# Moving full attention's context and norm from GpSimd to VectorE, and the shared expert's additions from the tile loop to its start

## The chip, the cores and the metric

The kernel runs on one core of one Trainium2 chip. The metric is the device time of one execution in microseconds, the median of three: 2552.65 us before the change (2549.75 to 2552.87). TensorE (PE) does matmuls, VectorE (DVE), ScalarE (ACT) and GpSimd (POOL) the elementwise work, SyncE (SP) issues most transfers. PEld is TensorE's weight load. Each engine runs its own instructions in the order in which they are written and waits on semaphores for the others.

## The reference

The network takes 16 sequences of 256 tokens, 128 features each (4096 tokens), and computes, in this order:

```
x = x + diff_attention(layernorm(x));   x = x + gelu_experts(layernorm(x))      # A1, F1
x = x + causal_attention(layernorm(x)); x = x + gelu_experts(layernorm(x))      # A2, F2
x = x + single_head_attention(layernorm(x))                                     # A3
x = x + full_block(layernorm(x))                                                # A4, F3
x = x + recurrence(layernorm(x))                                                # RI, RR, RM
x = x + full_block(layernorm(x))                                                # A5, F4
```

`full_block(X)` adds a 16-head attention without mask on `rmsnorm(X)` (so two norms stand in a row: the layernorm and the rmsnorm), and then an expert layer on `rmsnorm(X)`. Both expert layers send each token to 2 of 8 experts and add a shared expert that sees all tokens:

```
gelu layer:    x + mlp(x) + sum over 2 experts of w_e * (gelu(x @ ew1[e] + eb1[e]) @ ew2[e] + eb2[e])
               mlp(x) = gelu(x @ sh_w1 + sh_b1) @ sh_w2 + sh_b2
swiglu layer:  X + swiglu(h2) + sum over 2 experts of w_e * (silu(h2 @ e_gate[e]) * (h2 @ e_up[e])) @ e_down[e]
```

The x inside the gelu layer is already normalized, so its result is the outer x, plus the normalized x, plus the shared expert with its bias, plus the routed experts.

## The kernel before

X (the running sum) stays in SBUF. The stages A1, F1, A2, F2, A3, A4, F3, RI, RR, RM, A5, F4 follow one another, with a barrier between them. Two kinds of stage are touched.

**Attention stages** (A4 and A5 are the full ones). A sequence b has four head groups g; step n = 4b + g of every engine works on several groups at once, in an order written out by hand. In one step PE computes two halves of scores (L1662, with their transposed copies L1670 for the exponential), weighs V (L1697), transposes the maxima (L1712) and projects the next sequence. DVE reduces each half of the scores to its maxima, `top` (L1437), which frees the score bank for PE's next half; `with_max` (L1445) folds the maxima into Q. ACT takes exp (L1239) of each half, which frees the bank of the transposed scores, copies the weighed values out (L1243) and turns them into O (L1250). Once per sequence, around g = 1, the sums of the previous sequence are inverted (`reciprocals`, L1449, DVE) and O times the inverse is the context: `context(k)`. ACT may write the next sequence's O (L1250 at g = 1) only when the context has been computed (`ctx_ready`). `norm(b)` is the layernorm of a sequence two ahead, which ACT's `second_norm` (L1290) turns into the rmsnorm. In A4 and A5 both `context` (L1142) and `norm` (L1137) are POOL's; in A2 (the causal stage) both are DVE's (L1477, L1369). From the fifth sequence on, DVE also does the routing of the expert layer that follows, in pieces between the tops; one piece is L212, which adds counts in bf16.

**Expert stages** (F1 and F2 gelu, F3 and F4 swiglu). A stage starts with the shared expert over blocks of 512 tokens: blocks 0 to 5 (EARLY = 6) ahead of the expert tiles, blocks 6 and 7 after them. Per block PE does `shared_first` (L683, 8 matmuls) and `shared_second` (L703), ACT or ACT and DVE (`shared_hidden`, L466) the activation, and DVE adds the result to X (`add_result`, L479). In the gelu layer two more additions per block go to X, the normalized x (L469) and the bias (L473): `base_rows` and `base_bias`. Between these DVE computes the routing of the last 8 row tiles and then a table: which row of the buffer and which expert each of 71 tiles of 128 rows takes (L522 to L542, ends with `tab_ready`), then a mask for the padded rows (L547 to L551). POOL meanwhile sends the last rows to the buffer in DRAM.

Then the tile loop. SP loads the rows of tile k (L329); it may load tile k (k >= 3) only when tile k - 3 has been transposed and its row numbers have been read (`idx_ready`, `numbers`, L562 on DVE). `fetch(k)` (L589, DVE) copies the expert's weights, after it has loaded the expert's number into a register. PE transposes the rows (`tile_turn`, L730), does `tile_first` (L740) and `tile_second` (L752); DVE writes the result to SBUF (L579 or L581), POOL sends it to DRAM (L370). The weights of the two chosen experts come from a chain of small operations (L608 to L621), which in the swiglu layer goes to ACT and back in its middle.

In the gelu layer the additions of x and bias for block n - 1 stand in `shared_part(n)`, and those of blocks 6 and 7 inside the tile loop (`later(k)`, k = 8, 10, 12 and 14); two memsets of Y's padding (F1 only) stand at k = 20 and 22.

Of the kernel before, what the change touches and what calls it, by code (L numbers as in the profile page):

```python
# [14 lines left out]
P = 128  # L15
D = 128
# [212 lines left out]
def sparse_expert_stage(nc, tag, kind, G, w):  # L229
# [81 lines left out]

    base_added = sem("base_added")

    with st.block() as block:
        @block.sync
        def _(sp):
# [22 lines left out]
            for q in range(4):  # L339
                if q == 0:  # L340
                    for r in range(RING):
                        sp.wait_ge(back[r], NBACK * ((NTILE + RING - 1 - r) // RING))
                    sp.wait_ge(sh_added, EARLY)
                    if gelu:
                        sp.wait_ge(base_added, 2 * NBLK)
# [103 lines left out]
        def _(dve):  # L449
# [64 lines left out]
            if not gelu:  # L514
                shared_part(1)
# [10 lines left out]
            ch(dve.tensor_tensor(stE[:, :], endE[:, :], cE[:, :], ALU.subtract))  # L526
            dve.tensor_tensor(ge[:, :, :], kb(C["kidx"][:, :]), eb(endE[:, :]), ALU.is_ge)
# [5 lines left out]
            if not gelu:  # L533
                shared_part(2)
# [56 lines left out]
            def later(k):  # L591
# [2009 lines left out]
```

## Time and profile before

| what | value |
|---|---|
| median of three runs | 2552.65 us (2549.75 to 2552.87) |
| the profiled execution | 2552.87 us, its span 2551.2 us |
| busy: PE, DVE, ACT, POOL | 87%, 68%, 63%, 49% of the span |
| granted TensorE clock, mean | 0.946 |
| A4 (scores to the last context) | about 1335 to 1623 us of the span |
| A5 | about 2065 to 2351 us |
| shared blocks before the tiles: F1, F2, F3, F4 | about 463 to 517, 1014 to 1069, 1626 to 1670, 2355 to 2400 us |

The difference between the execution's time and its span, 1.7 us, lies around the program and is not touched. A busy share is an average over stages with different limits; each stage is read by itself.

### The profile page before, as it was taken

Reading aid. Unit: us, or ns where it says so; the run is one execution under the profiler, and the core shown is the slowest. Engines: PE = TensorE matmul, PEld = TensorE weight load, DVE = VectorE, ACT = ScalarE, POOL = GpSimd, SP = SyncE. Lnnn points to the kernel's source line nnn. Section 1 sums busy time; section 2 is a strip of 40 time slices with the busy share of each in tenths; the row PEclk is TensorE's granted clock in tenths of the full one; section 3 lists DMA queues with packets and bytes.
Section 4 is the critical chain, followed back from the end, with each engine's and each line's share of the span. In section 5 each row is a group of like instructions: output and inputs, shape, how many; then the busy total and the mean of one; then the engine's idle time right before and its main releaser. Section 6 shows DMA issues by size and latency. Waiting matters only on the chain. (4 is left out here: it accounts for less than half of the span.)

```text
span 2551.2 us, 59915 instructions
## 1 busy us (share of the span) xinstructions
PE 2226.8 (87%) x19192; PEld 1631.1 (64%) x19192; DVE 1734.4 (68%) x4747; ACT 1598.0 (63%) x3559; POOL 1251.7 (49%) x1743
## 2 busy tenths in 40 slices
PE   5999999799789887999779888899676788887996
PEld 3666666599556665799666555589333455555795
DVE  5677777444578786544667888666777667886666
ACT  3666666377566665577548888544465268887344
POOL 3456666445234555455123566557433334665563
PEclk9999999899799999999879999899788979999998
DMA  8000000322300001222200000223300000000225
GB/s 312 30 5 12 13 12 12 100 61 71 85 2 5 16 16 47 83 70 63 70 5 2 8 18 18 73 71 83 77 1 7 1 5 2 17 18 31 87 82 136
DMA packets 133603, 116.54 MB, mean 46 GB/s; under 512 B 22903, under 2 KB 119685, under 8 KB 131264
## 3 DMA queue, kind: packets, MB, share of 16 engines
q1 hardware_dynamic: 116032, 78.17, 10.5%
q0 software_dynamic: 17280, 34.65, 4.1%
q8 instruction: 163, 2.67, 0.4%
q14 instruction: 128, 1.05, 0.1%
HBM read 58.22 MB, written 56.36 MB: 45 GB/s over the span
## 5 line engine op out<-in xcount | busy, mean ns | idle before, releaser
L1239 ACT ACTIVATE A_Pm<-A_t 128x768 f32<-128x768 f32 (+1 forms) x512 | 468.7, 915 | 154.5 <-PE A_t L1670 150.3
L370 POOL DMA_INDIRECT ybuf<-F_yo,F_idx x284 | 315.9, 1112 | 241.4 <-DVE F_yo L579 145.3
L1437 DVE TENSOR_REDUCE A_padm<-A_s 128x4 f32<-128x1024 f32 x264 | 322.5, 1222 | 64.9 <-PE A_s L1662 63.4
L224 POOL DMA_INDIRECT xbuf<-xs,dst x256 | 269.9, 1054 | 105.8 <-issue 60.4
L1118 POOL TENSOR_SCALAR_AFFINE_SELECT A_Pm<-A_Pm 128x512 f32<-128x512 f32 x256 | 167.6, 655 | 292.9 <-ACT A_Pm L1239 291.3
L740 PE MATMUL F_hb<-F_xT,F_wt 128*128 128x128 f32 x2272 | 306.0, 278 | 0.7 <-issue 0.2
L1697 PE MATMUL A_ot<-A_Pm,A_V 128*32 128x256 f32 (+3 forms) x3640 | 295.5, 389 | 11.0 <-POOL A_Pm L1118 10.0
L1670 PE MATMUL A_t<-A_Q,A_K 32*128 32x256 f32 (+1 forms) x2560 | 304.3, 331 | 0.0
L740 PEld LDWEIGHTS F_hb<-F_xT,F_wt 128*128 128x128 f32 x2272 | 275.6, 191 | 6.8 <-issue 2.0
L1662 PE MATMUL A_s<-A_K,A_Q 32*128 32x256 f32 (+1 forms) x1584 | 202.1, 332 | 58.5 <-DVE A_padm L1437 40.8
L752 PE MATMUL F_out<-F_WA,F_g 128*128 x1704 | 245.5, 280 | 6.1 <-DVE F_g L570 3.0
L752 PEld LDWEIGHTS F_out<-F_WA,F_g 128*128 128x128 f32 x1704 | 212.4, 191 | 9.5 <-issue 7.8
L1662 PEld LDWEIGHTS A_s<-A_K,A_Q 32*128 32x128 f32 x1584 | 122.6, 187 | 144.5 <-DVE A_padm L1437 70.9
L589 DVE COPY F_wt<-F_WA 128x644 f32 (+1 forms) x284 | 130.9, 462 | 121.7 <-DVE F_yo L579 72.2
L1670 PEld LDWEIGHTS A_t<-A_Q,A_K 32*128 32x128 f32 x2560 | 202.0, 184 | 6.2
L1697 PEld LDWEIGHTS A_ot<-A_Pm,A_V 128*32 128x32 f32 (+1 forms) x3640 | 114.0, 113 | 121.4 <-issue 49.1
L426 ACT ACTIVATE F_g<-F_hb,F_wt 128x128 f32<-128x128 f32 x568 | 162.0, 368 | 33.1 <-PE F_hb L740 33.0
L1435 DVE TENSOR_REDUCE A_padm<-A_s 128x2 f32<-128x512 f32 x264 | 179.7, 681 | 0.0
L1434 DVE TENSOR_REDUCE A_padm<-A_s 128x2 f32<-128x256 f32 x264 | 111.5, 422 | 82.2 <-PE A_s L1662 80.9
L1243 ACT ACTIVATE A_OT<-A_ot 128x256 f32<-128x256 f32 (+1 forms) x260 | 113.9, 438 | 80.3 <-PE A_ot L1697 80.3
L1705 PE MATMUL A_ot<-ident,A_OT 128*128 128x128 f32 x650 | 128.6, 296 | 2.2 <-ACT A_OT L1243 2.2
L1445 DVE TENSOR_TENSOR A_Q<-A_Q,A_mt 128x256 fp32r<-128x256 f32 (+1 forms) x260 | 107.8, 415 | 31.3 <-PE A_mt L1712 19.8
(428 smaller groups left out, 4983.1 us busy)
## 6 DMA issues: line engine op xcount, KB each, us to landing
F_xr<-xbuf SPq DMA_DIRECT2D x284, 68.0 KB, 1.8
xbuf<-A_zero SPq DMA_DIRECT2D x16, 1088.0 KB, 17.6
xs<-ybuf SPq DMA_DIRECT2D x32, 512.0 KB, 6.9
ybuf<-F_yo,F_idx POOLq DMA_INDIRECT x284
xbuf<-xs,dst POOLq DMA_INDIRECT x256, 2.4
F_WA<-in_L_ffn_ew SPq DMA_DIRECT2D x2, 2048.0 KB, 9.1
F_WA<-in_L_ffn_ew SPq DMA_DIRECT2D x16, 256.0 KB, 5.6
F_WA<-in_L_ffn_e_gate SPq DMA_DIRECT2D x2, 1024.0 KB, 5.6
```

Of the source, the lines that this page charges most:

```text
L224: pool.indirect_dma_start(out=G["XBUF"][:, :], out_offset=bass.IndirectOffsetOnAxis(ap=G["dst"][:, t, c:c + 1], axis=0), in_=G["xs"][c][:, ...
L370: pool.indirect_dma_start(out=YBUF[:, :], out_offset=bass.IndirectOffsetOnAxis(ap=idx[n][:, h:h + 1], axis=0), in_=yo[r][:, h, :], in_offs ...
L426: last = act.activation(g[q][:, c, :], hb[2 * q + c // 2][:, c % 2 * TILE:(c % 2 + 1) * TILE], ACT.Gelu_apprx_tanh, bias=b1[r][:, c:c + 1])
L740: pe.matmul(hb[2 * q + c // 2][:, c % 2 * TILE:(c % 2 + 1) * TILE], w1[r][:, c * P:(c + 1) * P], xT[q][:, 0:TILE], start=True, stop=True). ...
L752: last = pe.matmul(outb[:, h * D:(h + 1) * D], g[q][:, c, h * P:(h + 1) * P], w2[:, bass.ds(e, 1), c, :].rearrange("p a d -> p (a d)"), st ...
L1118: pool.affine_select(out=keep, in_=keep, compare_op=ALU.is_ge, fill=0.0, base=0, pattern=[[0, 2], [0, 2], [1, P]], channel_multiplier=-1). ...
L1239: act.activation(Pm[r][:, j:j + 2, :], tbank[:, :].rearrange("p (j k) -> p j k", j=2)[:, :, 0:PW], ACT.Exp, scale=SCALE).then_inc(t_free, 1)
L1435: last = dve.reduce_max(tops[:, 1, :], two[:, :, P:PW], AX)
L1437: last = dve.reduce_max(tops.rearrange("p t j -> p j t"), sbank[:, :].rearrange("p (j t k) -> p j t k", j=2, t=TPS), AX)
L1662: last = pe.matmul(sbank[:, k * 512 + o:k * 512 + o + nk], QS[q][r, c + t * P:c + (t + 1) * P], KS[q][r, c:c + nk], start=not masked, stop ...
L1670: last = pe.matmul(tbank[:, k * 512 + keys(t).start:k * 512 + keys(t).stop], K1[q][r, c + t * P:c + (t + 1) * P], Q2[g % 2][r, q0:SEQ], st ...
L1697: last = pe.matmul(obank[h * VG:(h + 1) * VG, 0:NS * SEQ].rearrange("p (s q) -> p s q", s=NS)[:, :, q0:], V[q][:, s, g * QUAD // NS + h, : ...
```

## The change

It does two things.

1. In the full attention stages `context` and `norm` go from POOL to DVE, both at the place g = 1, second half, behind the second `top`, where the causal stage has them. The waits that POOL's part needed (`xhat_ready` ahead of `stat`) go.
2. In the expert stages `shared_part(1)` and `(2)` now stand ahead of the table's computation, `(3)` and `(4)` inside it, `(5)` behind `tab_ready`, `(6)` behind the mask; the waits of a shared part now hold the table up. In the gelu layer the additions of x and bias (`add_base`) stand directly ahead of the result's addition of the same block, with a wait after each; those of blocks 6 and 7, and the memsets of the padding, stand ahead of `fetch(0)` and no longer in the loop. `fetch(0)` and `fetch(1)` stand behind all that. `numbers(0)` moves behind the whole chain of the weights, and PE's first `tile_second` waits for the addition of block 5 (before: of block 4).

```diff
+            def add_base(b, step, n):
+                dve.tensor_tensor(XB[:, b + 1, :, :], XB[:, b + 1, :, :], xs[0][:, b * TPB:(b + 1) * TPB, 0:D], ALU.add).then_inc(step, 1)
+                dve.wait_ge(step, n + 1)
+                dve.tensor_tensor(XB[:, b + 1, :, :], XB[:, b + 1, :, :], b2[:, :].unsqueeze(1).to_broadcast([P, TPB, D]), ALU.add).then_inc(step, 1)
+                dve.wait_ge(step, n + 2)
...
-            if not gelu:
-                shared_part(1)
+            shared_part(1)
+            shared_part(2)
...
             ch(dve.tensor_tensor(stE[:, :], endE[:, :], cE[:, :], ALU.subtract))
+            shared_part(3)
...
-            if not gelu:
-                shared_part(2)
+            shared_part(4)
...
             dve.memset(spare[:, :], 0.0).then_inc(tab_ready, 1)
-            if gelu:
-                shared_part(1)
-                shared_part(2)
-            shared_part(3)
+            shared_part(5)
...
-            shared_part(4)
-            dve.wait_ge(experts_in, NEXP)
             if gelu:
+                dve.wait_ge(experts_in, NEXP)
                 dve.tensor_copy(WA[:, :, 512:516], be1[:, :, :]).then_inc(biases_set, 1)
+            for n in range(6, EARLY + 1):
+                shared_part(n)
+            if gelu:
+                for b in range(EARLY, NBLK):
+                    add_base(b, base_added, 2 * (b - EARLY))
...
+            if "pads" in w:
+                dve.memset(G["Y"][:, 0:PAD, :], 0.0)
+                dve.memset(G["Y"][:, NT - PAD:NT, :], 0.0)
...
             fetch(0)
             fetch(1)
-            shared_part(5)
+            shared_part(EARLY + 1)
             ch = Chain(dve, w_step, 0)
...
-            numbers(0)
             ch(dve.tensor_scalar(S[:, :], den[:, :], 1.0, None, ALU.add))
             ch(dve.reciprocal(W0[:, :], S[:, :]))
             ch(dve.tensor_tensor(W1_[:, :], e2[:, :], W0[:, :], ALU.mult))
             assert ch.n == W_STEPS
-            shared_part(EARLY + 1)
+            numbers(0)
             for k in range(NTILE):
...
-                later(k)
...
                 if k >= 1:
                     pe.wait_ge(y_ready, k)
                 else:
-                    pe.wait_ge(sh_added, EARLY - 1)
+                    pe.wait_ge(sh_added, EARLY * SHADD)
...
-                        if g == 0 and full:
-                            if b > 0:
-                                add_context(b - 1)
-                            norm(b + 2)
+                        if g == 0 and full and b > 0:
+                            add_context(b - 1)
                         elif g == 1:
                             next_root(b)
-                            if full:
-                                context(b)
...
             def stat(b):
-                if full and b > 2:
-                    dve.wait_ge(xhat_ready, b)
...
                 steps = {(0, 1): (next_stat,), (1, 0): (reciprocals,), (1, 1): (context, norm), (2, 1): (stat,)}
                 if full:
-                    steps = {(1, 0): (reciprocals,), (2, 1): (stat,)}
+                    del steps[0, 1]
```

DVE in A4, at g = 1 of a sequence with routing (A_padm: maxima, A_rec: inverses, A_ctx: context, Y here: the normalized sequence). Before:

```order
L1449 RECIPROCAL A_rec<-A_O 128x32
L195 TENSOR_REDUCE A_Msum<-A_Mb 128x8
L210 TENSOR_TENSOR A_prod<-A_oh,A_qv 128x64
L212 TENSOR_TENSOR Mrun<-Mrun,A_Msum 128x8
L1437 TENSOR_REDUCE A_padm<-A_s 128x2x2 x2
L1445 TENSOR_TENSOR A_Q_1<-A_Q_1,A_mt 128x256
```

The same place now:

```order
L1424 RECIPROCAL A_rec<-A_O 128x32
L195 TENSOR_REDUCE A_Msum<-A_Mb 128x8
L210 TENSOR_TENSOR A_prod<-A_oh,A_qv 128x64
L212 TENSOR_TENSOR Mrun<-Mrun,A_Msum 128x8
L1412 TENSOR_REDUCE A_padm<-A_s 128x2x2
L1452 TENSOR_TENSOR A_ctx<-A_O,A_rec 128x256
L1344 TENSOR_SCALAR Y<-X,A_mv,A_rs 128x128 x2
L1412 TENSOR_REDUCE A_padm<-A_s 128x2x2
L1420 TENSOR_TENSOR A_Q_1<-A_Q_1,A_mt 128x256
```

Three instructions now stand between two tops that stood back to back.

DVE in F1, from the addition of a block's result to the first copy of expert weights (F_WA: all experts' weights, F_wt: one expert's; TENSOR_LOAD is the load of the expert's number). Before:

```order
L479 TENSOR_TENSOR X<-X,F_out 128x512
L555 COPY F_WA<-gelu_be 128x8x4
L585 TENSOR_LOAD F_tab
L585 ISA x2
L589 ISA
L589 COPY F_wt<-F_WA 128x644
```

The same stretch now (here F_out is the result of block 4, before of block 2):

```order
L478 TENSOR_TENSOR X<-X,F_out 128x512
L471 TENSOR_TENSOR X<-X,xs 128x512
L473 TENSOR_TENSOR X<-X,gelu_b 128x512
L471 TENSOR_TENSOR X<-X,xs 128x512
L473 TENSOR_TENSOR X<-X,gelu_b 128x512
L594 MEMSET Y 128x512
L595 MEMSET Y 128x512
L587 TENSOR_LOAD F_tab
L587 ISA x2
L591 ISA
L591 COPY F_wt<-F_WA 128x644
```

The first weights are now fetched behind the result of block 4, the four additions for blocks 6 and 7 and the memsets.

DVE in F3, around the start of the table (F_gs: hidden values of the shared expert, F_cmp to F_stE: the table's first four operations). Before:

```order
L220 CAST dst<-F_dstf 128x16
L466 TENSOR_TENSOR F_gs<-F_ss,F_hb 128x512 x2
L522 TENSOR_TENSOR F_cmp<-F_nE,thr 128x256
L524 TENSOR_REDUCE F_cE<-F_cmp 128x8
L525 SCALAR_TENSOR_TENSOR F_endE<-e_one,F_cE 128x8
L526 TENSOR_TENSOR F_stE<-F_endE,F_cE 128x8
L527 TENSOR_TENSOR F_ge<-kidx,F_endE 128x584
```

The same place now:

```order
L220 CAST dst<-F_dstf 128x16
L468 TENSOR_TENSOR F_gs<-F_ss,F_hb 128x512 x4
L478 TENSOR_TENSOR X<-X,F_out 128x512
L523 TENSOR_TENSOR F_cmp<-F_nE,thr 128x256
L525 TENSOR_REDUCE F_cE<-F_cmp 128x8
L526 SCALAR_TENSOR_TENSOR F_endE<-e_one,F_cE 128x8
L527 TENSOR_TENSOR F_stE<-F_endE,F_cE 128x8
L468 TENSOR_TENSOR F_gs<-F_ss,F_hb 128x512 x2
L478 TENSOR_TENSOR X<-X,F_pos 128x512
L529 TENSOR_TENSOR F_ge<-kidx,F_endE 128x584
```

The table now starts behind block 2's hidden values and block 0's result, and its second part behind those of blocks 3 and 1.

## Rows read from the trace of the kernel before

**Rows 1.** Waits, 1345 to 1600 us (A4): us in total, times, longest.

```profile
PEld A_s L1662 <- DVE A_padm L1437: 30.3, 66, 1.0
```

**Rows 2.** Timeline of A4, g = 1 and 2, no routing piece between: start, duration, [idle before].

```profile
1447.05 1.23 DVE L1437 TENSOR_REDUCE A_padm<-A_s 128x4 f32<-128x1024 f32 x1 [0.40 <-PE A_s L1662]
...
1448.01 0.22 ACT L1250 ACTIVATE A_O<-A_ot 128x72 f32<-128x72 f32 x1
...
1448.37 0.38 PE L1662 MATMUL A_s<-A_K,A_Q 32*128 32x256 f32 x2
...
1448.91 1.23 DVE L1437 TENSOR_REDUCE A_padm<-A_s 128x4 f32<-128x1024 f32 x1 [0.64 <-PE A_s L1662]
1449.09 1.02 ACT L1239 ACTIVATE A_Pm<-A_t 128x1024 f32<-128x1024 f32 x1
...
1450.26 0.39 PE L1662 MATMUL A_s<-A_K,A_Q 32*128 32x256 f32 x2
...
1450.95 1.22 DVE L1437 TENSOR_REDUCE A_padm<-A_s 128x4 f32<-128x1024 f32 x1
```

**Rows 3.** Timeline of A2, the same place, with context and norm on DVE.

```profile
859.99 0.41 DVE L1477 TENSOR_TENSOR A_ctx<-A_O,A_rec 128x256 f32<-128x256 f32 x1
860.33 0.91 DVE L1369 TENSOR_SCALAR A_xn<-X,A_mv,A_rs 128x128 f32<-128x128 f32 x2
860.50 0.23 ACT L1250 ACTIVATE A_O<-A_ot 128x72 f32<-128x72 f32 x1 [0.59 <-DVE A_ctx L1477]
```

**Rows 4.** Timeline of A4, g = 1 with a routing piece; last row: A2.

```profile
1464.69 0.72 POOL L1142 TENSOR_TENSOR A_ctx<-A_O,A_rec 128x256 f32<-128x256 f32 x1 [3.07 <-DVE A_rec L1449]
...
1464.83 0.59 DVE L212 TENSOR_TENSOR Mrun<-Mrun,A_Msum 128x8 bf16<-128x8 bf16 x1
...
1465.35 1.21 DVE L1437 TENSOR_REDUCE A_padm<-A_s 128x4 f32<-128x1024 f32 x1
...
1467.25 1.02 ACT L1239 ACTIVATE A_Pm<-A_t 128x1024 f32<-128x1024 f32 x1 [0.25 <-PE A_t L1670]
...
878.29 0.16 DVE L212 TENSOR_TENSOR Mrun<-Mrun,A_Msum 128x8 bf16<-128x8 bf16 x1
```

**Rows 5.** Timeline of F1: shared block 4, numbers(0), turn of tile 3.

```profile
510.35 3.73 PE L703 MATMUL F_out<-gelu_ws,F_gs 128*128 128x128 f32 x32
...
515.73 0.15 DVE L562 TENSOR_TENSOR F_idx<-F_xr,F_inv 128x1 uint32<-128x1 f32 x1
...
522.43 0.27 PE L730 MATMUL F_xt<-ident,F_xr 128*128 128x128 f32 x1
```

**Rows 6.** Groups by line: forms xcount | busy us, mean ns | idle before, releaser.

```profile
L473 DVE TENSOR_TENSOR X<-X,gelu_b 128x512 f32<-128x512 f32 x16 | 11.0, 690 | 0.4
L579 DVE TENSOR_TENSOR F_yo<-F_out,F_wt 128x128 f32<-128x128 f32 x142 | 41.3, 291 | 77.7 <-PE F_out L752 77.4
L589 DVE COPY F_wt<-F_WA 128x644 f32 (+1 forms) x284 | 130.9, 462 | 121.7 <-DVE F_yo L579 72.2
```

**Rows 7.** One line's summary: the padding's memset; the row loads' landing.

```profile
L597 DVE MEMSET Y<- x1: 485/485/485, 560.0 to 560.0; 128x512 f32 x1
...
DMA to landing us min/median/max: 1.7/1.8/3.6
```

**Rows 8.** Timeline of F4: hidden values of block 4, weight chain, turn of tile 3.

```profile
2392.40 1.28 DVE L466 TENSOR_TENSOR F_gs<-F_ss,F_hb 128x512 f32<-128x512 f32 x2 [2.00 <-ACT F_ss L396]
...
2398.46 0.19 DVE L614 SCALAR_TENSOR_TENSOR d<-F_e,F_den 128x32 f32<-128x32 f32 x1
...
2405.16 0.27 PE L730 MATMUL F_xt<-ident,F_xr 128*128 128x128 f32 x1
```

**Rows 9.** Stretches: length, each engine's busy us (instructions), granted clock, DMA share, GB/s.

```profile
2382.88:2390.43 7.55, 7.55 (x33) 4.41 (x33) 7.22 (x16) 1.66 (x3) 5.72 (x7) 1.00 0.15 48
1799.80:1802.80 3.00, 0.01 (x1) 0.00 (x0) 2.55 (x6) 2.04 (x8) 0.00 (x0) 0.85 1.18 303
1334.80:1342.80 8.00, 8.00 (x70) 4.90 (x70) 4.07 (x4) 5.36 (x12) 4.51 (x10) 0.61 0.00 1
```

More of the change, by code:

```diff
@@ L310, in fetch_results @@
         eng.dma_start(xs[c][:, q * 8:(q + 1) * 8, 0:D], src).then_inc(returned[q], 16)
+    SHADD = 3 if gelu else 1
     base_added = sem("base_added")
+    BASE = 2 * (NBLK - EARLY) if gelu else 0
     with st.block() as block:
@@ L342, in _ @@
                         sp.wait_ge(back[r], NBACK * ((NTILE + RING - 1 - r) // RING))
-                    sp.wait_ge(sh_added, EARLY)
+                    sp.wait_ge(sh_added, EARLY * SHADD)
                     if gelu:
-                        sp.wait_ge(base_added, 2 * NBLK)
+                        sp.wait_ge(base_added, BASE)
                 for c in range(2):
@@ L483, in shared_part @@
                     shared_hidden(n)
-                if gelu and 1 <= n <= EARLY:
-                    base_rows(n - 1)
-                    base_bias(n - 1)
                 if n >= 2:
-                    add_result(n - 2)
+                    add_shared(n - 2)
             norm_late()
@@ L589, in fetch @@
                 dve.tensor_copy(wt[r][:, :], WA[:, bass.ds(e, 1), 0:WF].rearrange("p a c -> p (a c)")).then_inc(weights_ready, 1)
-            def later(k):
-                if gelu and k % 4 == 0 and EARLY <= k // 4 + EARLY - 2 < NBLK:
-                    base_rows(k // 4 + EARLY - 2)
-                elif gelu and k % 4 == 2 and EARLY <= k // 4 + EARLY - 2 < NBLK:
-                    base_bias(k // 4 + EARLY - 2)
-                elif "pads" in w and k == 20:
-                    dve.memset(G["Y"][:, 0:PAD, :], 0.0)
-                elif "pads" in w and k == 22:
-                    dve.memset(G["Y"][:, NT - PAD:NT, :], 0.0)
+            if "pads" in w:
+                dve.memset(G["Y"][:, 0:PAD, :], 0.0)
+                dve.memset(G["Y"][:, NT - PAD:NT, :], 0.0)
+            dve.wait_ge(experts_in, NEXP)
             if gelu:
                 dve.wait_ge(biases_set, 1)
+            dve.wait_ge(tab_ready, 1)
             fetch(0)
             fetch(1)
-            shared_part(5)
+            shared_part(EARLY + 1)
             ch = Chain(dve, w_step, 0)
@@ L641, in _ @@
                 if q == 3:
-                    dve.wait_ge(sh_added, NBLK)
+                    dve.wait_ge(sh_added, EARLY * SHADD + NBLK - EARLY)
                 for t in range(q * 8, (q + 1) * 8):
@@ L694, in shared_second @@
                 elif n >= EARLY:
-                    pe.wait_ge(sh_added, EARLY)
+                    pe.wait_ge(sh_added, EARLY * SHADD)
                 elif n > 1:
-                    pe.wait_ge(sh_added, n - 1)
+                    pe.wait_ge(sh_added, (n - 1) * SHADD)
                 elif n == 1:
@@ L748, in tile_second @@
                 else:
-                    pe.wait_ge(sh_added, EARLY - 1)
+                    pe.wait_ge(sh_added, EARLY * SHADD)
                 for h in range(HT):
@@ L1132, in add_context @@
                 pool.tensor_tensor(XS[:, b + S0 - 1, :, :], XS[:, b + S0 - 1, :, :], YS[:, b + S0 - 1, :, :], ALU.add)
-            def norm(b):
-                pool.wait_ge(rstd_ready, b + 1)
-                for t in range(TPS):
-                    last = pool.tensor_scalar(YS[:, b + S0, t, :], XS[:, b + S0, t, :], mv[:, t, 0:1], rs[:, t:t + 1], ALU.subtract, ALU.mult)
-                last.then_inc(xhat_ready, 1)
-            def context(k):
-                pool.wait_ge(norm_chain, k + 1)
-                pool.tensor_tensor(ctx[:, :, :].rearrange("p t (h d) -> p t h d", d=DV), O[:, :, :, 0:DV],
-                                   rec[:, :, :].unsqueeze(3).to_broadcast([P, TPS, NMAP, DV]), ALU.mult).then_inc(ctx_ready, 1)
             def route_norm(q):
@@ L1191, in _ @@
                 add_context(NSEQ - 1)
-                context(NSEQ)
             assert sends == EARLY * 2 * TPB - w["left"]
```

13 lines of the change are left out of this document (4 added, 9 removed).

## The prediction

> **What bounds the kernel now.** I began with the busy shares: PE leads everywhere, so the question in each stage is what makes PE wait. In A4 and A5 the list of waits gives one answer, the release of the score bank by DVE's top [rows 1]. PE, DVE and ACT are in lockstep there: each half step is scores, maxima, next scores, with exp beside it. The timeline shows how tight this is. PE's second scores at 1450.26 start 0.15 us after exp's end at 1450.11 (1449.09 + 1.02) and 0.12 after the top's end at 1450.14 (1448.91 + 1.23), with no idle printed before them [rows 2]: exp, the top and PE are late together. What is put on ACT's or DVE's side there moves everything behind it, and no engine has a store of work ahead to give the time back. In the expert stages the shared blocks run PE without a gap, and in the gelu tile loop DVE waits 77.7 us in 142 tiles for PE, 0.55 us a tile [rows 6]. PE bounds these; what can move the end is the handover from the shared blocks to the tiles.
>
> **Attention: what moves.** POOL gives up 17 contexts and 16 norms in each of A4 and A5. POOL was not waited for there by more than a few tenths, so this gives nothing back directly. DVE gets them behind the second top of g = 1. That DVE sat idle 0.64 us before the next top [rows 2] hides part of them: in A2 the pair took from 859.99 to 861.24 at most (0.41, then norm to 860.33 + 0.91), 1.25 us with a mask of POOL beside it [rows 3]. I take 1.0 here. Against a gap of 0.73 us between the tops (1447.05 + 1.23 less the 0.1 by which a follower starts early, to 1448.91) this delays the next top by about 0.3 us.
>
> ACT is hit harder. It may write O only after the context. In A2 that write starts 0.51 us after the context's start, and ACT had sat idle for 0.59 [rows 3]. In A4 the context would start at about 1448.20, O at 1448.71 instead of 1448.01 [rows 2]: 0.70 us late. The two copies and exp behind it are queued without idle, so exp ends 0.70 later, and PE's scores at 1450.26 with it. The larger of the two delays counts, 0.70. The next top follows PE's scores by 0.54 us (1448.37 to 1448.91), but at 1450.95 it came 0.69 after 1450.26, held by routing work: 0.15 is absorbed where there is routing. So 0.70 in the 4 sequences without routing, 0.55 in the 6 with their pieces elsewhere.
>
> In the 6 others L212 stands ahead of the top. It took 0.59 us while POOL's context ran from 1464.69 to 1465.41, and 0.16 in A2 [rows 4]. With POOL's context gone I take 0.16: the top starts at 1464.92 instead of 1465.35. O then starts at 1466.58 (1.14 + 0.51 later), exp 1.4 us behind it (1.08 as in rows 2, and an estimated 0.3 for a third copy), 1467.98 against 1467.25: 0.73 late, some 0.3 of which PE's and DVE's own lateness absorbs, 0.45 left.
>
> The Trainium skill (SBUF — State Buffer, section "Who interferes with whom") says that a VectorE instruction with two SBUF inputs and a GpSimd instruction that reads SBUF lock each other out, and that the one that starts second blocks fully. The row of 0.59 beside the running context agrees: 1464.83 + 0.59 is 1465.42, POOL's end. By that rule the stall is gone wherever POOL's context is gone; without it the 6 sequences would cost 0.43 more each, 5.2 us in both stages.
>
> Sum of a stage: 4 x 0.70 + 6 x 0.55 + 6 x 0.45 = 8.8 us. At the stage's very end DVE's context is a little shorter than POOL's, 0.3 less. Both stages: **17 us**. The bounds: only DVE's 0.2 to 0.3 a sequence counts, 7 us; everything counts and L212 stays slow, 20 x 0.70 + 12 x 1.1 = 27 us.
>
> **Expert stages: what is hidden.** The four additions and two memsets leave the tile loop. A tile has 0.55 us of DVE idle and its addition costs 0.69 [rows 6]; the tiles that had one kept PE's pace, so nothing is gained. The table becomes ready later, since it now waits for shared blocks: in F1 I count about 504.5, against rows that SP cannot load before 507.3, when POOL's last rows have landed; in F4 about 2398.4, against 2398.5. Just hidden. PE's `shared_second` waits for an addition two blocks back and still finds it done, except block 5 in F3 and F4, which waits for hidden values some 2.5 us late; what follows is later anyway.
>
> **Expert stages: the handover.** What decides is the load of tile 3's rows. SP may issue it only after `numbers(0)`, which ran at 515.73 in F1, long before need [rows 5]. Now it stands behind a queue on DVE. In F1 block 4's product is ready at 514.08 (510.35 + 3.73) [rows 5]. Then: its addition 0.6; four additions for blocks 6 and 7, 2.7 (0.69 each with a little overlap) [rows 6]; two memsets 0.97 [rows 7]; two fetches at 0.46 and some 0.4 of register load, 1.7 [rows 6]; block 5's three additions 2.0; the chain of five small operations 1.5 (an estimate at 0.3 each). That is 9.5, `numbers(0)` at 523.6. To it come about 0.15 for itself, 0.75 to SP's issue (estimate) and 1.8 to the landing [rows 7]: 526.3, against the turn at 522.43. F1 costs **4.0 us**, F2, without memsets, **3.1**. PE's first tiles fit into the gap.
>
> In F4 (F3 is its copy): block 4's hidden values at 2392.40 stay where they are [rows 8], 1.8 with block 2's addition. Then DVE works without pause: the rest of the table, hidden values and addition of one block, and the mask, which before filled 2382.88 to 2390.43, 7.55 us with 7.22 busy [rows 9]: 2401.75. Block 4's addition 0.6, two fetches 1.2 to 1.7, block 5's addition 0.6, and 0.8 to L614, which then comes at about 2405.1 instead of 2398.46 [rows 8]. ACT's exponential and the rest of the chain, 1.7 us (estimate), then `numbers(0)` at 2406.8, and 0.75 + 1.8 on top: 2409.4 against the turn at 2405.16 [rows 8]. **4.3 us** each for F3 and F4.
>
> Sum of the starts: 4.0 + 3.1 + 4.3 + 4.3 = **15.7 us**; bounds 12 (transfers quicker, the small chain shorter) and 20 (landing nearer its 3.6).
>
> **TensorE's clock.** In each of the four starts PE now stands still for about 3.2 us. In the trace the clock falls in such a gap: PE idle from 1799.8 for 3 us, the mean grant already 0.85, so it went from 2.4 to 1.2 GHz after 2.1 us. And from 1334.8 PE was busy for 8 us at a mean of 0.61, so 6.2 us at the lower level and 3.1 us of work lost [rows 9]. Elsewhere gaps of about 2 us passed without a fall. I take half of the starts at 2.7 us: **5 us**, bounds 0 and 12.
>
> **The sum.** 17 + 15.7 + 5 = 37.7 on the profiled execution's own 2552.87, which is 0.2 above the median: 2590.6, say 2590.
>
> **Rivals.** (1) The attention cost is hidden, only the starts count: the idle of 0.64 before a top and 0.59 of ACT in A2 speak for slack, the missing idle before 1449.09 and 1450.26 against it. 2552.9 + 15.7 + 5 = 2574. (2) The starts are hidden and only attention counts, if SP's load of tile 3 lands before PE has finished the first tiles: 2570; against it stand 7 us by which `numbers(0)` moves. (3) DVE becomes the bound in full: every moved microsecond counts, 32 x 1.0 in attention, L212 stays slow in 12, and the clock falls at all four starts: 2552.9 + 32 + 5 + 15.7 + 10 = 2615. For it speaks that DVE's tops release PE [rows 1]; against it the 0.64. (4) The other side: the shared port decides. With POOL's context gone, L212 gives 12 x 0.43 = 5.2 us on the path to PE, DVE's new work fits into its idle time, and ACT's write of O is never late: 2547.5. It holds only if the context ends before 1448.0, that is, if DVE had 0.7 us to spare ahead of it. (5) The change does not do what it says, and nothing moves, 2553: only if the order on DVE stayed, and it does not.
>
> **The numbers.** Forecast, both terms at work: 0.74. Rival 1: 0.08, rival 2: 0.06, rival 3: 0.07, rival 4: 0.02, rival 5: 0.03. The bounds of the unknown costs give 7 + 12 + 0 = 19 and 27 + 20 + 12 = 59; not all ends come together, so 2573 to 2606 holds the time 8 times in 10. A measurement of this kernel can tell 0.2%, 5 us. Faster by more than that 0.02, within it 0.03, slower 0.95.
>
> **What would show it.** In A4 and A5: ACT idle before L1250 at g = 1 with DVE's context as its releaser, some 0.6 to 1.1 us in each sequence; a period of 18.3 to 18.5 us instead of 17.9; L212 at 0.16. If ACT shows no such idle, the first term is wrong. In F1 to F4: PE's turn of tile 3 waits for a row load, SP before it for `numbers`, 3 to 4.5 us later than now counted from the shared blocks, and the tile pitch behind it is unchanged. If PE waits instead for weights or for the addition of block 5, the step with `numbers(0)` is wrong though the sum may hold. In the windows behind the gaps the granted clock tells the third term. Two things would break the sum: slack in the attention steps that the rows do not show, or a second wait in the handover behind tile 3.

## The result, and the profile after the change

| kernel | median, us | lowest to highest | runs |
|---|---|---|---|
| before | 2551.96 | 2549.75 to 2552.87 | 4 |
| changed | 2595.72 | 2595.09 to 2600.90 | 4 |

The ratio is 1.0181, with a 95% interval of 1.017 to 1.0193: the changed kernel is 43.8 us slower, where 37.7 were forecast (2590 us, range 2573 to 2606). The profiled execution of the changed kernel took 2601.83 us, its span is 2600.1 us, 48.9 longer than before; of that 2.3 us lie ahead of F1, in work that the change does not touch. Line numbers have shifted: the top is L1412 (before L1437), ACT's write of O L1227 (L1250), a tile's turn L723 (L730), `numbers` L564 (L562).

First the attention stages. The timeline of A4, g = 1 of a sequence without a routing piece at that place (columns as in [rows 2]; A_ctx is the context, Y here the normalized sequence):

```profile
1471.00 1.23 DVE L1412 TENSOR_REDUCE A_padm<-A_s 128x4 f32<-128x1024 f32 x1 [0.39 <-PE A_s L1637]
1472.14 0.41 DVE L1452 TENSOR_TENSOR A_ctx<-A_O,A_rec 128x256 f32<-128x256 f32 x1
1472.48 0.59 DVE L1344 TENSOR_SCALAR Y<-X,A_mv,A_rs 128x128 f32<-128x128 f32 x2
1472.65 0.23 ACT L1227 ACTIVATE A_O<-A_ot 128x72 f32<-128x72 f32 x1 [0.58 <-DVE A_ctx L1452]
1472.99 1.22 DVE L1412 TENSOR_REDUCE A_padm<-A_s 128x4 f32<-128x1024 f32 x1
1473.74 1.02 ACT L1216 ACTIVATE A_Pm<-A_t 128x1024 f32<-128x1024 f32 x1
1474.91 0.38 PE L1637 MATMUL A_s<-A_K,A_Q 32*128 32x256 f32 x2 [0.44 <-ACT A_Pm L1216]
```

[Rows 2] show the same sequence step before. There ACT wrote O 0.96 us behind the start of the first of the two tops (1448.01 against 1447.05); now it does so 1.65 us behind it (1472.65 against 1471.00), 0.69 later, and its idle of 0.58 names DVE's context. Exp and PE's scores follow, and the idle of 0.44 in front of the scores names exp. The two tops on DVE stand 1.99 apart where they stood 1.86 apart, so DVE's own delay is only 0.13. The waits of the stage, 1365 to 1620 us (engine, line, what it waited for: us in total, times, longest):

```profile
PEld A_s L1637 <- DVE A_padm L1412: 34.8, 64, 1.0
ACT A_O L1227 <- DVE A_ctx L1452: 11.4, 14, 1.2
```

The second row has taken the place of a wait of ACT for POOL's context, in the matching stretch of the kernel before, 1345 to 1600 us:

```profile
ACT A_O L1250 <- POOL A_ctx L1142: 0.8, 5, 0.2
```

Where L212 stands in the piece, it is short now, as in A2 in [rows 4]:

```profile
1489.43 0.16 DVE L212 TENSOR_TENSOR Mrun<-Mrun,A_Msum 128x8 bf16<-128x8 bf16 x1
```

Counted from one start of the reciprocals to the next, a sequence without routing takes 17.19 us where it took 16.47. With routing, the periods are 18.61 and 18.25 in turn, where they were 17.97 and 17.82. From its first scores to its last reciprocals A4 costs 9.3 us (the first come 20.1 us later than before, the last 29.4 later), and A5, measured in the same way, 10.1.

Then the start of the tiles in F1 (numbers(0) is L564, the turn of tile 3 L723):

```profile
516.80 0.69 DVE L478 TENSOR_TENSOR X<-X,F_out 128x512 f32<-128x512 f32 x1 [3.33 <-PE F_out L696]
...
526.52 0.23 DVE L564 TENSOR_TENSOR F_idx<-F_xr,F_inv 128x1 uint32<-128x1 f32 x2
...
529.31 0.47 PE L723 MATMUL F_xt<-ident,F_xr 128*128 128x128 f32 x1 [2.80 <-DMA F_xr<-xbuf]
```

From block 4's addition to `numbers(0)` DVE needs 9.72 us, where the prediction added up 9.5. Tile 3's turn, which waits for its rows, comes 2.79 us behind the start of `numbers(0)` (forecast 0.15 + 0.75 + 1.8 = 2.70), and PE stands for 2.80 us.

F4 looks different (F_ss: ACT's part of the shared hidden values; d<-F_e: the step ahead of the second exponential; L415: that exponential; L419: ACT's copy of a turned tile):

```profile
2444.35 2.05 PE L696 MATMUL F_pos<-swiglu_ws,F_gs 128*128 128x128 f32 x16 [2.22 <-DVE X L478]
...
2449.11 0.19 DVE L610 SCALAR_TENSOR_TENSOR d<-F_e,F_den 128x32 f32<-128x32 f32 x1
2449.34 0.23 ACT L415 ACTIVATE F_e<-d 128x32 f32<-128x32 f32 x1 [8.22 <-DVE d L610]
2449.47 0.35 ACT L419 ACTIVATE F_xT<-F_xt,swiglu_nw 128x128 f32<-128x128 f32 x1
...
2449.96 0.44 PE L723 MATMUL F_xt<-ident,F_xr 128*128 128x128 f32 x1 [3.45 <-ACT F_xT L419]
```

PE waits twice here, and neither wait is for rows: 2.22 us ahead of block 5's second matmuls, for the addition of block 3, and 3.45 us ahead of tile 1's turn. Tile 0 had been turned at 2446.24, but ACT copies it only behind the exponential at 2449.34, which waits for DVE's chain. When tile 3's turn comes at 2454.03, its rows are there. F3 shows the same two waits, 2.22 and 3.48 us.

The waits of DVE in this start, 2399 to 2450 us, give the reason for its lateness:

```profile
DVE F_gs L468 <- ACT F_ss L398: 8.0, 3, 4.7
```

Before, the same wait came to 2.9 us in the same stretch of F4:

```profile
DVE F_gs L466 <- ACT F_ss L396: 2.9, 3, 2.0
```

The granted clock in F1 behind the first tiles (stretches as in [rows 9]):

```profile
526.51:529.31 2.80, 0.00 (x1) 0.00 (x1) 1.51 (x7) 0.00 (x0) 0.48 (x1) 0.80 0.11 31
529.31:532.99 3.68, 3.68 (x17) 3.68 (x18) 0.14 (x1) 1.53 (x5) 0.51 (x1) 0.50 0.27 75
532.99:535.85 2.86, 2.86 (x18) 2.86 (x18) 0.85 (x3) 1.53 (x5) 1.09 (x1) 0.65 0.00 0
```

A granted clock of 0.50 is 1.2 GHz. The two busy stretches lose 0.50 x 3.68 + 0.35 x 2.86 = 2.8 us of work, and tiles 3 and 4 together take 2.75 us longer than their usual 1.90 each.

### The profile page after: what moved, and what is told of

Its sections match the earlier page's. It is cut to its first block and busy times, and to the rows that moved or that the text cites. A ratio compares the mean times of both kernels' runs of the same rounds, so it can differ in the third digit from the quotient of the medians.

```text
span 2600.1 us, 59924 instructions
## 1 busy us (share of the span) xinstructions
PE 2246.4 (86%) x19192; PEld 1646.6 (63%) x19192; DVE 1761.2 (68%) x4845; ACT 1597.1 (61%) x3559; POOL 1179.9 (45%) x1645
## 5 line engine op out<-in xcount | busy, mean ns | idle before, releaser
L1412 DVE TENSOR_REDUCE A_padm<-A_s 128x4 f32<-128x1024 f32 x264 | 322.6, 1222 | 55.9 <-PE A_s L1637 53.2
L733 PE MATMUL F_hb<-F_xT,F_wt 128*128 128x128 f32 x2272 | 311.3, 281 | 3.0 <-issue 1.5
L733 PEld LDWEIGHTS F_hb<-F_xT,F_wt 128*128 128x128 f32 x2272 | 281.0, 195 | 9.4 <-issue 3.2
L1672 PEld LDWEIGHTS A_ot<-A_Pm,A_V 128*32 128x32 f32 (+1 forms) x3640 | 116.6, 113 | 127.1 <-issue 60.3
L1043 POOL TENSOR_TENSOR A_rs<-A_mv,A_epst 128x2 f32<-128x2 f32 x72 | 18.4, 255 | 294.8 <-DVE A_mv L1338 294.4
```

The source lines that it names most:

```text
L733: pe.matmul(hb[2 * q + c // 2][:, c % 2 * TILE:(c % 2 + 1) * TILE], w1[r][:, c * P:(c + 1) * P], xT[q][:, 0:TILE], start=True, stop=True). ...
L1412: last = dve.reduce_max(tops.rearrange("p t j -> p j t"), sbank[:, :].rearrange("p (j t k) -> p j t k", j=2, t=TPS), AX)
L1672: last = pe.matmul(obank[h * VG:(h + 1) * VG, 0:NS * SEQ].rearrange("p (s q) -> p s q", s=NS)[:, :, q0:], V[q][:, s, g * QUAD // NS + h, : ...
```

## The experiments

Each kernel below was timed 5 to 12 times, beside the kernel before on the same chip. A chip's runs of the kernel before scattered by up to 15 us, so where a few us are in question the traces decide. Two measures are used: the period of a sequence in A4, which repeats to a few hundredths of a us, and in the expert stages the distance in us from the stage's first transposition to the turns of tiles 3 and 10. The second scatters more. In the seven kernels whose expert stages are those of before, turn 10 came at 72.8 to 74.2 in F1, 72.9 to 74.4 in F2, 59.9 to 62.4 in F3 and 60.3 to 61.9 in F4. So a difference of under 1.5 us in that table, in F3 of under 2.5, can be scatter.

| kernel | ratio to before (95% interval) | F1: to turn 3, 10 | F2 | F3 | F4 |
|---|---|---|---|---|---|
| before | 1 | 59.49, 72.77 | 61.10, 74.37 | 49.56, 60.61 | 50.27, 61.69 |
| changed | 1.0181 (1.0170 to 1.0193) | 64.09, 80.11 | 63.85, 79.10 | 55.11, 66.05 | 54.94, 67.11 |
| starts_alone | 1.0090 (1.0068 to 1.0112) | 63.84, 79.81 | 63.75, 79.03 | 54.33, 65.69 | 54.25, 65.18 |
| num_early | 1.0074 (1.0060 to 1.0088) | 61.15, 77.52 | 61.17, 76.01 | 54.45, 66.43 | 54.29, 66.37 |
| num_turn | 1.0061 (1.0047 to 1.0075) | 62.01, 76.78 | 60.24, 75.06 | 53.21, 64.59 | 53.23, 64.26 |
| adds_loop | 1.0039 (1.0025 to 1.0053) | 60.18, 73.90 | 61.30, 74.94 | 54.12, 66.26 | 54.30, 65.81 |
| swi_order | 1.0046 (1.0032 to 1.0060) | 63.94, 79.89 | 63.38, 78.14 | 50.26, 61.65 | 49.64, 60.65 |

| kernel | ratio to before (95% interval) | periods in A4: no routing, routing | L212 |
|---|---|---|---|
| before | 1 | 16.47; 17.97 and 17.82 | 0.59 |
| changed | 1.0181 (1.0170 to 1.0193) | 17.19; 18.61 and 18.25 | 0.16 |
| att_alone | 1.0065 (1.0048 to 1.0082) | 17.18; 18.62 and 18.25 | 0.16 |
| ctx_alone | 1.0063 (1.0043 to 1.0082) | 17.18; 18.61 and 18.24 | 0.16 |
| norm_alone | 0.9997 (0.9984 to 1.0010) | 16.50; 17.95 and 17.82 | 0.59 |
| ctx_early | 1.0009 (0.9996 to 1.0022) | 16.63; 17.96 and 17.91 | 0.16 |
| mrun_later | 0.9982 (0.9969 to 0.9996) | 16.49; 17.97 and 17.38 | 0.16, elsewhere |
| att_mrun | 1.0072 (1.0058 to 1.0086) | 17.19; 18.61 and 18.17 | elsewhere |

### The two halves apart: att_alone and starts_alone

The first keeps only the hunks in the attention stages, the second only those in the expert stages.

> The kernel before with the attention part alone: context and norm on DVE in A4 and A5, expert stages as before. Theory (ACT's write of O waits for DVE's context): ACT idle of 0.6 to 1.2 us before that write in every sequence, periods 17.2 (no routing), 18.25 and 18.6 us (routing), 17 to 19.5 us in all, so about 2570 us. Rival (the attention cost of the change comes from the expert parts beside it): under 5 us, 2557 at most.

> The kernel before with the expert part alone, attention as before. Theory: the four handovers lose what they lose in the changed kernel, 7.4 + 5.1 + 5.2 + 4.4 = 22 us, and with att_alone the two add up: about 2574 us. Rival (the two parts share a cause, such as the granted clock): well below 2574 alone, and the two costs do not add up to the 43.8 us of the whole.

0.65% of 2556 us is 16.6 us, 0.90% is 23 us. Together that is 39.6 of 43.8 us. The traces agree with the whole to a tenth of a us in the attention steps and to about 1 us in the starts (F4: 2 us at turn 10), so the halves hardly act on each other. The intervals (12 to 21 and 17 to 29 us) can't tell whether the remaining 4 us are real.

### Which of the two moved steps costs: ctx_alone and norm_alone

```diff
 # ctx_alone: norm stays on POOL
-                    steps = {(1, 0): (reciprocals,), (2, 1): (stat,)}
+                    steps = {(1, 0): (reciprocals,), (1, 1): (context,), (2, 1): (stat,)}
 # norm_alone: context stays on POOL
-                    steps = {(1, 0): (reciprocals,), (2, 1): (stat,)}
+                    steps = {(1, 0): (reciprocals,), (1, 1): (norm,), (2, 1): (stat,)}
```

> The kernel before with context alone on DVE (behind the second top of g = 1), norm left on POOL. Theory (ACT waits for the context): nearly all of the attention cost stays, 15 to 19 us, about 2569 us, although DVE gets only 0.41 us a sequence. Rival (DVE's added work counts, 0.41 of 1.0 us a sequence): 7 to 8 us, 2560. A second rival (the 0.64 us of DVE idle hides a context): 2552.

> The kernel before with norm alone on DVE (same place), context left on POOL. Theory: norm's 0.6 us fits into DVE's gap of 0.73 us between the tops and ACT is not late: 0 to 3 us, at most 2556; the addition L212 keeps its 0.59 us, since POOL's context is still there. Rival (DVE's added work counts, 0.59 of 1.0 us): 10 to 11 us, 2563.

Context alone gives the whole cost, norm alone nothing that the runs can tell. The timeline of ctx_alone, A4:

```profile
1454.24 0.41 DVE L1469 TENSOR_TENSOR A_ctx<-A_O,A_rec 128x256 f32<-128x256 f32 x1
1454.75 0.23 ACT L1242 ACTIVATE A_O<-A_ot 128x72 f32<-128x72 f32 x1 [0.58 <-DVE A_ctx L1469]
1454.97 1.23 DVE L1429 TENSOR_REDUCE A_padm<-A_s 128x4 f32<-128x1024 f32 x1 [0.31 <-PE A_s L1654]
```

DVE is even idle for 0.31 us ahead of the next top, so it has no work too much; the cost is ACT's 0.58. In norm_alone the normalization fills DVE's gap and ends nothing's wait:

```profile
1452.74 0.22 ACT L1243 ACTIVATE A_O<-A_ot 128x72 f32<-128x72 f32 x1
1452.91 0.59 DVE L1360 TENSOR_SCALAR Y<-X,A_mv,A_rs 128x128 f32<-128x128 f32 x2
1453.64 1.23 DVE L1428 TENSOR_REDUCE A_padm<-A_s 128x4 f32<-128x1024 f32 x1
```

The rival that counts DVE's added microseconds had the shares the other way round (0.41 to 0.59) and falls.

### The same work on DVE, the context earlier: ctx_early

```diff
-                    del steps[0, 1]
+                    steps = {(1, 0): (reciprocals, context), (1, 1): (norm,), (2, 1): (stat,)}
```

> Attention part alone, both context and norm on DVE, but context directly behind the reciprocals (g = 1, first half) instead of behind the second top; expert stages as before. DVE does the same work as in att_alone. Theory (the cost is ACT's wait for the context): the context then ends 0.7 us behind the start of the reciprocals (POOL's: 1.05), ACT no longer waits, the top at 0.74 has 0.39 us of idle for it, L212 is 0.16: periods 17.8 and 17.9, 0 to +3 us in all, ratio 1.000 to 1.001. Rival (DVE's added work costs): as att_alone, ratio 1.0065.

```profile
1468.24 0.43 DVE L1459 TENSOR_TENSOR A_ctx<-A_O,A_rec 128x256 f32<-128x256 f32 x1
1468.82 0.23 ACT L1234 ACTIVATE A_O<-A_ot 128x72 f32<-128x72 f32 x1
1468.96 0.16 DVE L212 TENSOR_TENSOR Mrun<-Mrun,A_Msum 128x8 bf16<-128x8 bf16 x1
1469.04 1.22 DVE L1419 TENSOR_REDUCE A_padm<-A_s 128x4 f32<-128x1024 f32 x1
```

ACT shows no idle before its write. DVE does the same work as in att_alone, and the cost of 16.6 us is gone to within the interval (0.9996 to 1.0022); by the traces some 1.5 us a stage are left. So it was the place of the context that cost 16.6 us. It does not follow that the move to DVE is free at the better place: in the sequences with L212 the end of its stall, 0.59 to 0.16 us, pays for most of it, as the next experiment shows.

### The addition beside POOL's context: mrun_later and att_mrun

```diff
     def taken(self, dve, n, counted):
-        if counted:
-            dve.tensor_tensor(self.G["Mrun"][:, :], self.G["Mrun"][:, :], self.Msum[:, :], ALU.add)
...
-    def places(self, dve, n):
+    def places(self, dve, n, counted=False):
+        if counted:
+            dve.tensor_tensor(self.G["Mrun"][:, :], self.G["Mrun"][:, :], self.Msum[:, :], ALU.add)
```

mrun_later makes this edit in the kernel before, att_mrun in att_alone.

> The kernel before with one edit: the addition L212 (counts, bf16) stands with the routing piece of g = 2 instead of that of g = 1, where POOL's context runs. Theory of the shared port (0.59 against 0.16 us beside no POOL work): the top of g = 1 starts 0.4 to 0.5 us earlier in 12 sequences, of which at most 0.27 each reaches PE (its scores come at 4.22 there against 3.95 without the piece): 2 to 3 us faster, ratio 0.999. Rival (the stall goes to the operation beside it, or is L212's own): no change in the start of the top.

> Attention part alone, and the addition L212 moved to the routing piece of g = 2 as in mrun_later. Theory (the 0.43 us that mrun_later gained per sequence were the lock-out beside POOL's context, which is on DVE here): nearly no gain, at most 0.1 us in each of 12 sequences, ratio 1.006. Rival (it was the addition's own place in DVE's queue): 5 us less than att_alone, ratio 1.0045.

In mrun_later the top starts at once beside POOL's context, and the addition takes 0.16 where it now stands:

```profile
1463.27 0.71 POOL L1142 TENSOR_TENSOR A_ctx<-A_O,A_rec 128x256 f32<-128x256 f32 x1 [3.06 <-DVE A_rec L1449]
1463.42 1.22 DVE L1437 TENSOR_REDUCE A_padm<-A_s 128x4 f32<-128x1024 f32 x1
...
1466.99 0.16 DVE L214 TENSOR_TENSOR Mrun<-Mrun,A_Msum 128x8 bf16<-128x8 bf16 x1
```

Counted from the reciprocals, the top starts 0.51 us earlier (0.57 us behind them, before 1.08), and the period falls from 17.82 to 17.38 or 17.39, by 0.43 or 0.44 us. The expectation had let at most 0.27 of it reach PE and was wrong on that. Twelve such sequences are 5.2 us, and 0.18% of 2556 us is 4.6. Where the context is on DVE, the same edit gains 0.08 us (18.25 to 18.17), as the addition itself has left the queue. So the greater part of the gain, some 0.35 us a sequence, belongs to the overlap with POOL's context. The Trainium skill (SBUF — State Buffer, section "Who interferes with whom") has this as an exclusive lock between a VectorE instruction with two SBUF inputs and a GpSimd instruction that reads SBUF. The traces of both kernels agree with it: 0.59 us beside POOL's context and 0.16 elsewhere.

This also says what ctx_early's even balance is made of. Its period in these sequences is 17.91 us, with the stall gone and the context on DVE; mrun_later has 17.38, with the stall gone and the context on POOL. So in twelve sequences DVE's added work ahead of the top does cost, 0.53 us each less the 0.08 of the addition, and the stall's end hides it. mrun_later is the fastest kernel here, faster than the changed one and, by an interval that just leaves out 1, than the one before.

### `numbers(0)` ahead of the first fetch: num_early

```diff
             dve.wait_ge(tab_ready, 1)
+            numbers(0)
             fetch(0)
...
             assert ch.n == W_STEPS
-            numbers(0)
```

> The expert part alone (as starts_alone) with numbers(0) moved ahead of fetch(0). Theory (in F1 and F2 PE waits for tile 3's rows, which wait for numbers(0)): F1 falls from 7.3 to 1 to 2.5 us, F2 from 4.7 to 0 to 1.5, and the clock does not fall there; F3 and F4 keep their 5.4, since ACT's copy of tile 0 stands behind the exponential that waits for DVE. In all 9 us less than starts_alone. Rival (numbers(0) is what counts in all four, as the prediction had it): F3 and F4 fall too, 15 us or more less. Second rival (the first tile_second's wait for block 5's addition is next in line): F1 loses 3 us or more.

PE no longer waits for rows in F1 and F2, and tile 3's turn comes 2.7 and 2.6 us earlier. But at turn 10 F1 still costs 4.75 us and F2 1.64, while F3 and F4 are not better than in starts_alone. By the ratios the whole gains some 4 us where the theory had 9, and the two intervals overlap, so even that gain is not shown by the times. In F1 other waits for DVE follow at once, each with its own row (F_WA<- and X are block 5's additions, F_wt the weights of the tile):

```profile
521.87 1.13 PE L733 MATMUL F_hb<-F_xT,F_wt 128*128 128x128 f32 x8 [1.41 <-DVE F_wt L591]
...
524.79 1.15 PE L745 MATMUL F_out<-F_WA,F_g 128*128 x8 [0.79 <-DVE X L478]
...
527.29 1.94 PE L733 MATMUL F_hb<-F_xT,F_wt 128*128 128x128 f32 x8 [1.24 <-ACT F_xT L419]
```

The third row names ACT's copy, which was done at 526.37 (526.09 + 0.28); the weights came from DVE only at 527.18 (526.69 + 0.49), 0.11 ahead of PE's start. And the clock falls all the same:

```profile
525.78:530.74 4.96, 3.72 (x20) 3.51 (x19) 1.62 (x7) 1.53 (x5) 0.99 (x1) 0.66 0.21 55
```

Of the two rivals the second came out for F1, with 4.75 us: the wait for block 5's addition and for the weights is next in line. The theory that one operation, `numbers(0)`, is the price falls; what remains is that all of these stand in one late queue.

### ACT's copy of tile 0 ahead of the exponential: num_turn

```diff
-            if not gelu:
-                act.wait_ge(fx_ready, 1)
-                act.activation(e2[:, :], d2[:, :], ACT.Exp).then_inc(ex_ready, 1)
...
             tile_turned(0, 0)
+            if not gelu:
+                act.wait_ge(fx_ready, 1)
+                act.activation(e2[:, :], d2[:, :], ACT.Exp).then_inc(ex_ready, 1)
```

> As num_early, and in F3 and F4 ACT copies tile 0 ahead of the second exponential instead of behind it. Theory: tile 1's turn no longer waits 3.5 us for ACT; F3 and F4 fall from 5.4 to about 3 us (2.2 of it the wait of block 5's second matmuls for block 3's addition), F1 and F2 as in num_early. Rival (DVE's chain is what ends last in F3 and F4, ACT's place does not matter): F3 and F4 stay at 5.

The wait of 3.45 us ahead of tile 1's turn shrinks to 0.55, but the copy of tile 1 now stands behind the late exponential, and the turn of tile 2 waits for it:

```profile
2423.00 0.30 PE L723 MATMUL F_xt<-ident,F_xr 128*128 128x128 f32 x1 [1.74 <-ACT F_xT L416]
```

Tile 3's turn comes 1.1 to 1.2 us earlier than in num_early, in both stages, which is within the scatter of this measure. At turn 10, F3 keeps 4.0 and F4 2.6 us; the theory had about 3, its rival 5, and with this scatter the result decides between them for F4 at most. What the rows do show is that ACT's order moves the wait on by a tile: 3.45 us become 0.55 and 1.74. The exponential still waits for DVE.

### The additions back in the loop: adds_loop

```diff
-            if gelu:
-                for b in range(EARLY, NBLK):
-                    add_base(b, base_added, 2 * (b - EARLY))
...
-            if "pads" in w:
-                dve.memset(G["Y"][:, 0:PAD, :], 0.0)
-                dve.memset(G["Y"][:, NT - PAD:NT, :], 0.0)
...
                 if k + 2 < NTILE:
                     fetch(k + 2)
+                later(k)
```

`later(k)` is that of before; the rest is starts_alone.

> The expert part alone with the four additions of blocks 6 and 7 and the two memsets back in the tile loop (tiles 8 to 22), numbers(0) still behind the whole weight chain. Theory (in F1 and F2 the queue on DVE ahead of the first tiles is the price, of which these are 3.7 and 2.7 us): at the tenth turn F1 falls from 7.0 us over before to 0.5 to 3, F2 from 4.7 to 0.5 to 2; F3 and F4 unchanged; 6 to 9 us less than starts_alone. Rival (numbers(0) behind the chain is the price, whatever stands ahead): F1 and F2 keep more than half.

At turn 10 F1 costs 1.13 us instead of 7.04, F2 0.57 instead of 4.66, though `numbers(0)` still stands behind the whole chain. PE's wait for tile 3's rows is 0.28 us:

```profile
523.08 0.33 PE L730 MATMUL F_xt<-ident,F_xr 128*128 128x128 f32 x1 [0.28 <-DMA F_xr<-xbuf]
```

and the granted clock stays at 1.00 with PE busy for 1.78 of 3 us:

```profile
520.70:523.70 3.00, 1.78 (x14) 1.59 (x15) 0.97 (x4) 2.25 (x10) 0.00 (x0) 1.00 0.19 42
```

3.7 us of queue taken away give back 5.9 us in F1, the clock's loss with it. Both stages are within the scatter of before or close to it. By the ratios the whole gains 13 us over starts_alone, by the traces of F1 and F2 10; 6 to 9 were expected.

### The table's old place in F3 and F4: swi_order

```diff
             shared_part(1)
-            shared_part(2)
+            if gelu:
+                shared_part(2)
...
-            shared_part(4)
+            shared_part(4 if gelu else 2)
...
-            shared_part(5)
+            shared_part(5 if gelu else 3)
```

and so on down to the chain, as the kernel before has it; `numbers(0)` keeps its new place.

> The expert part alone, but in F3 and F4 the shared parts stand in the table's computation where they stood before; numbers(0) stays behind the whole weight chain there. Theory (DVE waits for hidden values with the table's work queued behind it, and this lost time makes its chain late): DVE's waits for ACT before the tiles fall from 8.0 to about 2.9 us, F3 and F4 cost 0 to 1 us instead of 5, F1 and F2 as in starts_alone: 9 us less than that. Rival (numbers(0)'s new place is what costs in F3 and F4): they keep 3 us or more.

F3 costs 1.04 us at turn 10 and F4 is 1.0 below before; both lie within the scatter of this measure. DVE's wait for ACT is back at the value of before:

```profile
DVE F_gs L468 <- ACT F_ss L398: 2.9, 3, 2.0
```

The result agrees with the theory, and `numbers(0)` behind the chain costs nothing in these stages that this measure can tell. By the ratios the whole takes 11 us less than starts_alone, where 9 were expected.

## Why the prediction was right or wrong

**Attention.** The mechanism was the one forecast; ctx_alone and norm_alone show that the context carries the cost, and ctx_early that its place behind the top does. Sizes, as forecast and as measured: 0.70 in a sequence without routing, 0.72; a pair of routed sequences 0.55 + 0.45 = 1.00, and 0.64 + 0.43 = 1.07; 8.8 a stage, 9.3 in A4 and 10.1 in A5; 17 in all, timed alone 16.6 (12 to 21). Of A5's 10.1 us, 1.1 lie ahead of its first reciprocals, and they are not the change's: from the first scores to there the kernel before took 19.46 us, the changed one 20.54, and starts_alone, whose A5 is that of before, 20.67. L212 came to 0.16. The period was given as 18.3 to 18.5 and is 18.25 and 18.61. One term was mis-sized without effect: DVE's own delay ahead of the next top was put at 0.3 us from A2's rows, where norm took 0.91 [rows 3]; it takes 0.59 in A4, and the delay is 0.13. It did not count, since the larger delay does.

**Attention, rivals.** Rival 4's price was real: ending L212's stall is worth about the 0.43 us a sequence that it named, 5.2 us in all with the addition's own 0.08 us in each, and mrun_later collects it. Its other half, that ACT is never late, did not hold where the change put the context, and holds where ctx_early puts it. Rival 3's idea, that added work on DVE counts, holds for ctx_early's context in the sequences with L212 (0.45 us each), but its price of 1.0 us in all 32 does not. Rivals 1 and 5 are out, and so is rival 2, since the starts alone cost 23 us.

**Starts, F1 and F2.** The queue on DVE was added up almost to the tenth (9.5 against 9.72). Tile 3's turn was forecast 4.0 and 3.1 us late and is 4.6 and 2.75 late, with PE waiting for the row load as the prediction said. What was wrong is the sentence that tile 3's load decides: num_early takes that load away and leaves most of F1's cost (4.75 of 7.04 us), because weights and block 5's addition wait in the same queue.

**Starts, F3 and F4.** The size held, the step failed. The prediction put the step ahead of the exponential (L614, now L610) 6.6 us behind its old place, at 50.2 us from the stage's first transposition (2405.1 less 2354.9); it came at 50.0 (2449.11 less 2399.09). But then it said that PE waits for tile 3's rows, behind `numbers(0)`, and it took F3 and F4 as copies of F1. In fact PE waits for block 3's addition (2.22 us) and for ACT's copy of tile 0 behind the exponential (3.45 us). The first was named and set aside; the second was missed, because ACT's queue behind the exponential was not read. The cost at turn 3 is 5.6 and 4.7 us against 4.3 each. That the lateness comes from DVE's waits for hidden values with the table queued behind them is shown by swi_order.

**The clock.** It fell at all four starts, not at half of them, and cost less each time: from turn 3 to turn 10, F1 loses 2.7 us, F2 2.0, and F3 and F4 lose some 0.5 us each ahead of turn 3 (turns 1 to 3 take 4.11 and 4.07 us where they took 3.56). That is 5.7 us against the 5 forecast: two errors that cancel, so the size of this term was luck. One premise of "half of the starts" was misread, too. The prediction said that gaps of about 2 us passed elsewhere without a fall. In the trace of before, two of the three gaps of about 2 us that began at the full clock have a lower grant in the 3 us behind them (columns as in [rows 9]):

```profile
1914.39:1917.39 3.00, 3.00 (x4) 1.14 (x5) 2.95 (x3) 0.10 (x1) 0.00 (x0) 0.52 0.00 0
1926.83:1929.83 3.00, 3.00 (x5) 1.13 (x6) 2.97 (x3) 2.29 (x3) 0.00 (x0) 0.72 0.00 0
1939.28:1942.28 3.00, 3.00 (x7) 1.22 (x8) 2.96 (x3) 2.45 (x3) 0.00 (x0) 1.00 0.00 0
```

PE had been idle for 2.03 us ahead of the first and for 1.86 us ahead of each of the other two.

**The rest.** Forecast 17 + 15.7 + 5 = 37.7. By the trace the attention stages cost 19.4 and the four starts, clock included, 22.9 (7.34 + 4.73 + 5.44 + 5.42 at turn 10), 42.3 us. The profiled execution has 6.6 us more than that. 2.3 of them lie ahead of F1, 1.5 between F1's last turn and F2, 2.1 between F2's last turn and A4's first scores; F4's tile loop is 1.6 shorter. A2 and A3, which fill most of the stretches that grew, are not edited, and what sets this is open. Some 2 us more lie in F2's tile loop, where the pitch now rises by 0.1 to 0.3 us at two neighbouring tiles in every six. The change's edits do not explain this either: norm_alone, whose F2 is that of before, shows the same pattern in a part of the loop, and num_early and swi_order, whose F2 is changed, hardly any of it. What sets it stays open.

## What to carry to other kernels

Before a step is moved from an idle engine to a busier one, look at who waits for its result, not at how busy the new engine is: 0.41 us of context behind a top, once a sequence, cost 16 us a kernel; with the same 0.41 us ahead of the top the kernel is some 3 us slower by the traces. Even that small number is two effects that nearly cancel, DVE's added work and the end of L212's stall, and only a kernel with one of them alone shows it. Where work is put between blocks that wait for another engine, everything behind it inherits the wait, and each engine whose queue holds a first step of the next phase has to be read (here ACT's, behind an exponential). A duration several times that of its twins, like 0.59 against 0.16, is worth an experiment even when the change at hand doesn't aim at it; it led to the only kernel here that is faster than before.

## What was not expected of the hardware

- TensorE's granted clock fell in num_early's F1 (mean 0.66 over 4.96 us) though no wait of PE there was longer than 1.5 us; ahead of it PE had been busy for 1.54 of 3.41 and 2.16 of 2.95 us. The prediction had looked for the fall in single gaps of about 3 us only.
- POOL's side gets longer as well. Its context takes 0.72 us in the sequences with L212 [rows 4] and 0.63 elsewhere, as in the row below of the kernel before. L212 is not the cause: mrun_later has taken it away, and the context there still takes 0.71. What starts beside the context in both kernels is L210, 0.22 us of DVE with two inputs in SBUF; that it is the cause is not shown, as no run takes it away.

```profile
1446.73 0.63 POOL L1142 TENSOR_TENSOR A_ctx<-A_O,A_rec 128x256 f32<-128x256 f32 x1 [2.54 <-DVE A_rec L1449]
```

- The normalization of a sequence takes 0.59 us on DVE in A4 and 0.91 in A2 [rows 3], where a mask of POOL runs beside it; that mask takes 0.92 us there and 0.64 elsewhere:

```profile
859.98 0.92 POOL L1118 TENSOR_SCALAR_AFFINE_SELECT A_Pm<-A_Pm 128x512 f32<-128x512 f32 x1
```
